# Key halves stacked by copies within SBUF, and batch 0's values moved into the first normalisation

**Trace summary.** The page is one execution under the profiler, slowest core; times in us unless marked ns, Lnnn a source line. Parts: engine busy times, 40 slices in busy tenths (PEclk is TensorE's granted clock), DMA queues, the critical chain, the costliest instruction groups (busy, mean ns, idle before and its releaser), DMA issues.

```text
span 951.3 us, 35522 instructions
## 1 busy us (share of the span) xinstructions
PE 826.9 (87%) x15910; PEld 563.9 (59%) x15910; DVE 506.4 (53%) x812; ACT 493.2 (52%) x552; POOL 91.9 (10%) x70
## 2 busy tenths in 40 slices
PE   6799999999899989999999899969656669977977
PEld 2457677667577677677677576735212245456466
DVE  3765744544535535535445445247699663354564
ACT  2156677767667667677667677823300122241522
POOL 2000000000000000000000000000256420000000
PEclk9999999999999999999999999989797799997989
DMA  7588587887796895896887797301100000000001
GB/s 201 134 261 192 128 193 174 174 183 169 152 196 150 170 193 140 177 206 148 165 186 174 156 194 166 93 3 42 26 0 0 0 1 1 0 1 1 0 1 45
DMA packets 88400, 109.31 MB, mean 115 GB/s; under 512 B 10048, under 2 KB 83776, under 8 KB 88000
## 3 DMA queue, kind: packets, MB, share of 16 engines
q1 hardware_dynamic: 88256, 107.09, 50.3%
HBM read 78.20 MB, written 27.28 MB: 111 GB/s over the span
## 4 chain that ended last, share of the span: by engine, by line
PE 71%; DVE 19%; issue 6%; DMA 2%; ACT 1%; DVEq 0%; SPq 0%; ACTq 0%
PE PS L452 17%; PE PS L367 11%; PE PS L488 11%; PE PS L357 10%; DVE arena L1223 4%; PE PS L244 4%; DVE arena L1215 3%; DVE arena L377 2%; DVE arena L379 2%; PE PS L684 2%; PE PS L252 2%; DMA arena<-ctx_t 2%; PE PS L231 2%; PE PS L425 2%; PE PS L933 1%
## 5 line engine op out<-in xcount | busy, mean ns | idle before, releaser
L527 ACT ACTIVATE arena<-PS 128x1024 f32<-128x1024 f32 (+1 forms) x416 | 403.0, 1021 | 195.3 <-PE PS L488 195.1
L452 PE MATMUL PS<-arena 128*32 128x128 f32 x6656 | 234.9, 274 | 15.1 <-issue 15.1
L452 PEld LDWEIGHTS PS<-arena 128*32 128x32 f32 x6656 | 191.8, 110 | 62.0 <-issue 52.4
L415 DVE COPY arena<-PS 128x512 f32<-128x512 f32 (+1 forms) x128 | 74.1, 589 | 185.0 <-PE PS L367 185.0
L488 PE MATMUL PS<-arena 64*128 64x128 f16 (+1 forms) x3328 | 137.1, 220 | 10.2 <-issue 7.3
L488 PEld LDWEIGHTS PS<-arena 64*128 64x128 f16 (+1 forms) x3328 | 98.4, 97 | 53.4 <-issue 31.1
L377 DVE TENSOR_SCALAR arena<-PS,WA 128x512 f16<-128x512 f32 (+1 forms) x128 | 81.0, 633 | 92.2 <-PE PS L357 92.0
L367 PE MATMUL PS<-WA,arena 96*32 96x128 f32 (+1 forms) x3264 | 116.5, 277 | 7.7 <-issue 5.3
L357 PE MATMUL PS<-arena,WA 96*32 96x512 f32 (+1 forms) x1024 | 110.3, 523 | 11.2 <-DMA arena<-ctx_t 8.1
L367 PEld LDWEIGHTS PS<-WA,arena 96*32 96x32 f32 (+1 forms) x3264 | 84.3, 109 | 22.9 <-issue 7.2
L432 POOL TENSOR_TENSOR arena<-arena,WA 128x512 f16<-128x512 f32 x32 | 33.3, 1041 | 555.5 <-PE PS L452 528.6
(11 more groups left out here) (181 smaller groups left out, 702.9 us busy)
## 6 DMA issues: line engine op xcount, KB each, us to landing
arena<-k_turn SPq DMA_DIRECT2D x256, 128.0 KB, 4.1
arena<-ctx_t SPq DMA_DIRECT2D x32, 600.4 KB, 6.2
arena<-k_turn SPq DMA_DIRECT2D x128, 144.2 KB, 4.1
k_turn<-arena SPq DMA_DIRECT2D x128, 128.0 KB, 3.0
k_turn<-arena SPq DMA_DIRECT2D x64, 144.2 KB, 2.9
WB<-w_b SPq DMA_DIRECT2D x1, 3402.5 KB, 13.9
arena<-arena SPq DMA_DIRECT2D x12, 128.0 KB, 2.4
X<-x_t SPq DMA_DIRECT2D x1, 1024.0 KB, 8.8
```

What stands on the lines that cost most here:

```text
L415: return V.tensor_copy(v_sb[u][0:rows, 4 * g:4 * g + n, :, 0:16], ps[0:rows, bank, 0:n * P].rearrange("p (n h m) -> p n h m", n=n, h=PAIRS))
L452: mm = PE.matmul(ps[32 * c:32 * c + 32, 4 + u, r * P:(r + 1) * P], v_sb[u][0:rows, i, h, :], p_sb[buf][0:rows, h * P:(h + 1) * P], start=( ...
L527: A.activation(p_sb[P_RING[NB * u + i]][0:rows, :].rearrange("p (a n) -> p a n", a=2), ps[0:rows, 2 * par:2 * par + 2, :], ACT.Exp, scale= ...
```

**Timings so far.**

- time, median of 3: 956.04 us (954.43 to 959.81)
- the profiled execution's own time: 953.09 us
- its span in the profile: 951.3 us
- TensorE busy: 826.9 us (87%)
- VectorE busy: 506.4 us (53%)
- ScalarE busy: 493.2 us (52%)
- DMA packets of the hardware queue: 88256, 107.09 MB, 50.3% of 16 engines' span
- HBM read, written: 78.20 MB, 27.28 MB
- mean granted TensorE clock: 0.953

**Task.**

```python
x = x + xattn(layernorm(x), ctx_768, ...)
x = x + attn(layernorm(x), ...)
x = x + ffn(layernorm(x), ...)

def xattn(query, key_value, Wq, bq, Wk, bk, Wv, bv, Wo, bo):
    q = (query @ Wq + bq).reshape(B, Nq, H, D).transpose(0, 2, 1, 3)
    k = (key_value @ Wk + bk).reshape(B, Nkv, H, D).transpose(0, 2, 1, 3)
    v = (key_value @ Wv + bv).reshape(B, Nkv, H, D).transpose(0, 2, 1, 3)
    attn = softmax(clip(einsum('bhqd,bhkd->bhqk', q, k) * D ** -0.5, -1e4, 1e4))
    return einsum('bhqk,bhkd->bqhd', attn, v).reshape(B, Nq, C) @ Wo + bo
```

**Change tried.** The DRAM tensor and its stores are gone. Each of the four copies of a piece goes straight from k_parts to k_stack within SBUF, to every fourth partition; k_parts has two buffers, one for each batch of a pair, and rows of keys are padded to 13 x 128 columns. The host lays out the query weights and masks to match. Batch 0's value units become units 4 to 7 (two between the centring and the means of the first normalisation, two between its variance and its spreading back), the queries units 8 to 11, and the first two scores stand ahead of key units 14 and 15.

```diff
-K_COPIES = 4
+K_LOADS = 4
+ROW = 13 * P
+EDGE = 32
-K_STORES = 2
...
+        k_parts1 = sb("k_parts1", [P, 2 * EDGE + 2 * ROW], F16)[:, 2 * EDGE:]
...
-        ctx_sb = [carve(NKV)[0:CKV, :] for _ in range(2)]
-        k_parts = halves(2 * NKV).rearrange("p (a k) -> p a k", a=2)
+        ctx_sb = [carve(ROW)[0:CKV, 0:NKV] for _ in range(2)]
+        k_parts = [halves(2 * ROW).rearrange("p (a k) -> p a k", a=2),
+                   k_parts1.rearrange("p (a k) -> p a k", a=2)]
...
-        k_turn = nc.dram_tensor("k_turn", (2, 2, 2, 64, NKV), F16).ap()
...
-        def norm_pe(pe, tag, src_ready, between=None):
+        def norm_pe(pe, tag, src_ready, between=None, ahead=None):
...
+            if ahead is not None:
+                ahead()
             for c in range(NC):
                 pe.wait_ge(s["norm_squared"], base(tag) + c + 1)
                 mm = mean_of(square, c, kind, 4)
...
-                dve.wait_ge(k_stored[c], stacked)
+                dve.wait_ge(k_stacked[u][c], stacked)
...
-        def store_keys(queue, u, piece):
-            c, k0, k1 = K_PIECES[piece]
-            for half in range(2):
-                queue.dma_start(k_turn[u, half].rearrange("a p k -> p a k")[:, :, k0:k1],
-                                k_parts[64 * half:64 * half + 64, :, k0:k1]).then_inc(k_stored[piece], 16)
         def stack_keys(queue, u, piece):
             c, k0, k1 = K_PIECES[piece]
-            for half in range(2):
-                rows = k_turn[u, half].rearrange("a (x g) k -> (a x) g k", g=4)[:, :, k0:k1]
-                for c in range(2):
-                    at = 64 * half + 32 * c
-                    queue.dma_start(k_stack[u][at:at + 32, :, k0:k1], rows).then_inc(k_stacked[piece], 16)
+            for a in range(2):
+                for copy in range(2):
+                    queue.dma_start(k_stack[u][2 * copy + a::4, :, k0:k1], k_parts[u][:, a, k0:k1])\
+                        .then_inc(k_stacked[u][piece], 16)
...
                 for u in range(2):
-                    for piece, (c, k0, k1) in enumerate(K_PIECES):
-                        sp.wait_ge(s["turn_out"], turn(j, 4 + 4 * u + c) + 3)
-                        store_keys(nc.sync, u, piece)
                     if u == 1 and not last:
                         sp.wait_ge(s["turn_ps"], turn(j, 15) + 1)
                         load_context(2 * j + 4, 0)
-                    for piece in range(3):
-                        sp.wait_ge(k_stored[piece], 16 * K_STORES * (2 * j + 3 + u))
+                    for piece, (c, k0, k1) in enumerate(K_PIECES):
+                        sp.wait_ge(s["turn_out"], turn(j, 4 + 4 * u + c) + 3)
                         if piece == 0:
                             sp.wait_ge(s["score_ps"], NB * (2 * j + 1 + u))
                         stack_keys(nc.sync, u, piece)
...
-            norm_pe(pe, "norm1", lambda c: pe.wait_ge(s["x_in"], 16))
+            norm_pe(pe, "norm1", lambda c: pe.wait_ge(s["x_in"], 16),
+                    between=lambda: first_values((6, 7)), ahead=lambda: first_values((4, 5)))
             pe.wait_ge(*norm_ready("norm1", 0))
-            for i in range(4, 8):
-                pe.wait_ge(s["turn_out"], i + 1)
-                pe_queries(0, i - 4, 6 + i % 2).then_inc(s["turn_ps"], 1)
             for i in range(8, 12):
                 pe.wait_ge(s["turn_out"], i + 1)
-                pe_values(0, i - 8, 6 + i % 2).then_inc(s["turn_ps"], 1)
+                pe_queries(0, i - 8, 6 + i % 2).then_inc(s["turn_ps"], 1)
             pe.wait_ge(ctx_in[1], 16)
-            for i in range(12, AHEAD):
-                pe.wait_ge(s["turn_out"], i + 1)
-                pe_keys(1, i - 12, 6 + i % 2).then_inc(s["turn_ps"], 1)
+            for i in (12, 13):
+                next_keys(i)
             pe.wait_ge(*norm_ready("norm1", NC - 1))
             pe.wait_ge(s["ones_set"], 2)
             for i in range(2):
                 pe_scores(pe, 0, 0, i)
+            for i in (14, 15):
+                next_keys(i)
             pe_body(pe, 0, first=True)
```

More of the change, by code:

```diff
@@ L109, in sem @@
             return stack.enter_context(nc.semaphore(name))
+        arena = sb("arena", [P, 14 * TOK])
+        k_parts1 = sb("k_parts1", [P, 2 * EDGE + 2 * ROW], F16)[:, 2 * EDGE:]
         WA = sb("WA", [P, WIDTHS[0]])
@@ L115, in perceiver @@
         AT = sb("AT", [P, TOK])
-        arena = sb("arena", [P, 14 * TOK])
         small = sb("small", [P, 1024])
@@ L138, in chunk @@
             return buf[:, c * CH:(c + 1) * CH]
-        used = [0]
+        used = [EDGE]
         def carve(cols):
@@ L148, in halves @@
             return carve(cols // 2).bitcast(F16)
-        ctx_sb = [carve(NKV)[0:CKV, :] for _ in range(2)]
-        k_parts = halves(2 * NKV).rearrange("p (a k) -> p a k", a=2)
+        ctx_sb = [carve(ROW)[0:CKV, 0:NKV] for _ in range(2)]
+        k_parts = [halves(2 * ROW).rearrange("p (a k) -> p a k", a=2),
+                   k_parts1.rearrange("p (a k) -> p a k", a=2)]
         k_stack0 = used[0]
-        k_stack = [halves(4 * NKV).rearrange("p (g k) -> p g k", g=4) for _ in range(2)]
+        k_stack = [halves(4 * ROW).rearrange("p (g k) -> p g k", g=4) for _ in range(2)]
         k_stack1 = used[0]
@@ L180, in perceiver @@
         gq_sb = small[:, 128:128 + NQ]
-        q_back = k_parts[:, 0, 0:4 * P]
+        q_back = k_parts[0][:, 0, 0:4 * P]
         row_neg = small[:, 258:259]
@@ L200, in perceiver @@
         ctx_in = [sem("ctx_in0"), sem("ctx_in1")]
-        k_stored = [sem("k_stored0"), sem("k_stored1"), sem("k_stored2")]
-        k_stacked = [sem("k_stacked0"), sem("k_stacked1"), sem("k_stacked2")]
+        k_stacked = [[sem("k_stacked%d%d" % (u, piece)) for piece in range(3)] for u in range(2)]
         PE, V, A, G = nc.tensor, nc.vector, nc.scalar, nc.gpsimd
@@ L275, in norm_act, with norm_dve @@
             A.activation(stat[0][:, 0:n], ps[:, 4, 0:n], ACT.Sqrt, bias=eps[:, 0:1]).then_inc(s["norm_root"], 1)
-        def norm_dve(dve, tag, between=None):
+        def norm_dve(dve, tag, between=None, ahead=None):
             src, dst, centred, square, kind = NORMS[tag]
@@ L369, in pe_values, with dve_keys @@
             return mm
-        def dve_keys(dve, c, bank, stacked, high):
+        def dve_keys(dve, u, c, bank, stacked, high):
             k0, n = KCH[c]
-            hi, lo = k_parts[:, 0, k0:k0 + n], k_parts[:, 1, k0:k0 + n]
+            hi, lo = k_parts[u][:, 0, k0:k0 + n], k_parts[u][:, 1, k0:k0 + n]
             if stacked is not None and c < 3:
-                dve.wait_ge(k_stored[c], stacked)
+                dve.wait_ge(k_stacked[u][c], stacked)
             V.tensor_scalar(hi, ps[:, bank, 0:n], bias("x_bk"), None, ALU.add).then_inc(s["k_high"], 1)
@@ L444, in pe_pv @@
             if i == 0:
-                values = turn(j, 3) if u else turn(j - 1, 15) if j else AHEAD - 5
+                values = turn(j, 3) if u else turn(j - 1, 15) if j else AHEAD - 9
                 pe.wait_ge(s["turn_out"], values + 3)
@@ L481, in pe_scores @@
             if i in (0, 4, 8):
-                pe.wait_ge(k_stacked[i // 4], 16 * K_COPIES * (b + 1))
+                pe.wait_ge(k_stacked[u][i // 4], 16 * K_LOADS * ((b - u) // 2 + 1))
             pe.wait_ge(s["exp_done"], n + 1)
@@ L553, in dve_turn @@
                 b = 2 * j + 2 + u
-                dve_keys(dve, c, bank, 16 * K_STORES * b, 4 * b + c + 1)
+                dve_keys(dve, u, c, bank, 16 * K_LOADS * (j + 1), 4 * b + c + 1)
             else:
@@ L756, in _ @@
                 sp.wait_ge(s["turn_out"], c + 1 + 2)
-                store_keys(nc.sync, 0, piece)
-            for piece in range(3):
-                sp.wait_ge(k_stored[piece], 16 * K_STORES)
                 stack_keys(nc.sync, 0, piece)
@@ L764, in _ @@
                 sp.wait_ge(s["turn_out"], AHEAD - 4 + c + 1 + 2)
-                store_keys(nc.sync, 1, piece)
                 if piece == 0:
-                    sp.wait_ge(s["turn_ps"], AHEAD - 4)
+                    sp.wait_ge(s["turn_ps"], AHEAD - 8)
                     sp.dma_start(ctx_sb[0], ctx_t[2, :, :]).then_inc(ctx_in[0], 16)
-            for piece in range(3):
-                sp.wait_ge(k_stored[piece], 2 * 16 * K_STORES)
                 stack_keys(nc.sync, 1, piece)
@@ L826, in q_turn @@
                     q_blocks(2 * j + u, u).then_inc(s["q_ready"], 1)
-            pool.wait_ge(s["turn_out"], 8 + 2)
+            pool.wait_ge(s["turn_out"], 12 + 2)
             with pool.Fori(0, HALF // NC) as j:
@@ L867, in _, with first_values, next_keys @@
                 pe_keys(0, i, 6 + i % 2).then_inc(s["turn_ps"], 1)
-            norm_pe(pe, "norm1", lambda c: pe.wait_ge(s["x_in"], 16))
+            def first_values(units):
+                for i in units:
+                    pe.wait_ge(s["turn_out"], i + 1)
+                    pe_values(0, i - 4, 6 + i % 2).then_inc(s["turn_ps"], 1)
+            def next_keys(i):
+                pe.wait_ge(s["turn_out"], i + 1)
```

(33 more changed lines are left out.)

**Predicted.** The prediction took TensorE to bound the loop, and VectorE and TensorE in turns the prologue. From 956 us it took 4 us for the prologue and 6 us for the loop: 946 us, range 935 to 955.

**After the run.** Run time went down by 4.9%.

| | before | after |
|---|---|---|
| time, median | 957.35 us (954.43 to 959.81, 4 runs) | 910.77 us (908.06 to 912.29, 4 runs) |
| the profiled execution's own time, its span | 953.09, 951.3 us | 908.06, 906.3 us |
| TensorE busy | 826.9 us (87%) | 808.5 us (89%) |
| hardware queue's packets, MB, share of 16 engines | 88256, 107.09, 50.3% | 60608, 80.85, 28.5% |
| HBM read, written | 78.20, 27.28 MB | 25.73, 1.05 MB |

The ratio is 0.9512, 95% interval 0.9471 to 0.9552: 4.9% faster, 46.6 us by the medians. The prediction's range ended at 935 us. In three sets of runs the kernel before took 957.35, 954.39 and 952.39 us by the medians; a difference of a few microseconds between kernels of different sets is within that drift.

A forecast was written before the change was run, and what follows sets the result against it.

The forecast's parts named there:

- the prologue: Ahead of the loop: moving the value units and the first scores saves about 4 us in sum.
- the term for the loop: Loop over pairs: without the stores, a fifth to a third of some 25 us comes back, about 6 us.
- The rival that the prediction named for a slower kernel: Loop: copies to every fourth partition land later, pauses double in some pairs, adding some 12 us: 964 us; slower 0.05.
- The stores and the turn through DRAM: Loop: the turn's latency is worth nothing directly; dropping 192 store transfers of 128 and 144 KB gives about 6 us.
- the means: Prologue, first normalisation: behind two value units of about 1.08 us, the means begin about 2.1 us later.
- batch 1's keys: Prologue: moving the value units from between queries and next keys gives 4.4 - 2.1 = 2.3 us.
- from there to the first product: Prologue: scores ahead of key units 14 and 15 remove the pause up to 43.28 us, about 2 us.
- The price of a pause: Loop: TensorE stands still about 2 us, about once a pair, where DMA engines are full; some 25 us counted.

**Why the kernel became 46.6 us faster, and where the prediction went wrong.**

The forecast was 946 us (935 to 955), with 4 us from the prologue and 6 us from the loop; 910.77 us were measured, against 957.35 us before. The sign was right, the size was 46.6 us where 10 were forecast, and nearly all of the miss is in the loop, which became 39.4 us shorter.

**The main cause is the partitions that the stacking writes.** Before, each of the four transfers of a piece filled a block of 32 neighbouring partitions; now each writes every fourth of all 128. With this put into the kernel before, the turn through DRAM and all its stores kept, it took 926.8 us against 952.4: 25.6 us, more than half of the gain. In the changed kernel with the turn through DRAM put back, going back to blocks (and to the stores' old shape) cost 18 us (937.9 against 919.9). In the kernel before, the loads that fill the stack landed in 3.3 us instead of 4.1, and a packet took 71.7 ns instead of 84.5 on average. The Trainium skill, "SBUF — State Buffer", section "Door 1: The DMA port swizzle", has a transfer's bandwidth depend on how many of 16 ports its partitions reach; by its mapping a block such as 0 to 31 reaches eight and every fourth of 128 reaches all. The sign agrees with the two runs; neither shows a port. The order in which DRAM is read changed along with the partitions in both runs and wasn't tried apart.

**How that reaches the end.** TensorE is the limit of the loop and doesn't wait for keys. It waits for its own instructions. Its pauses lie multiples of 127.3 matmuls apart, and each ends 2.2 to 3.2 us behind the start of a 16.4 KB packet of the instruction queue; the same one was 2.09 us long before and 0.51 after. Before, the data's packets filled the engines around a context load (share 1.09 from 345 to 357 us), and the block came late. After, the like stretch has a share of 0.69. That the instruction packet waits among the data's is read from these times; no run moved the instruction packets alone. Over a stretch of the same 13700 matmuls, which took 537.0 us before and 498.0 after, pauses over 0.15 us went from 28.5 us to 4.4, and clock that TensorE wasn't granted from 6.8 us to nothing: 30.9 of 39.0 us.

**The step that failed** is the term for the loop. The prediction held that dropping the stores leaves the overlap of the context load with the twelve stacking copies, where the pause falls, and so expected only a fifth to a third of some 25 us of pauses back, 6 us. The loop gave 39.4 us. The overlap was rightly found to be the place of the pause, and it is still there. But the sum has no term for how long the engines are full in it, and that fell: a packet took 84.5 ns on average before and 61.8 after, and 24 of the 28.5 us of pauses went. The rival that the prediction named for a slower kernel was this same detail, each copy writing every fourth partition, from an SBUF source; it had the sign the wrong way round for the partitions.

**The stores and the turn through DRAM**, which the prediction thought the gain of the loop, are worth 9.1 us: with the turn put back alone the kernel took 919.9 us. With only the stores put back, read by nobody though the copies wait for them, it took 926.0 us, more than with both, and why is open. Its pauses were up to 3.0 us long at a mean DMA share of 0.57 from 60 to 560 us, so that mean doesn't set them. Both runs also move the copies behind the stores in SyncE's queue.

**The prologue** was forecast at 4 us. In the traces the first product with values moved from 47.06 to 41.88 us, 5.2 us: the means began 1.5 us later, where 2.1 were allowed, batch 1's keys began 3.0 us earlier where 2.3 were forecast, and from there to the first product another 2.2 us went where 2 were forecast. With the old prologue put back into the changed kernel that product stood at 46.23 us, so 4.4 us are the prologue's own, as forecast; the kernel took 913.2 us, 2.5 us more, with ranges that overlap.

**The price of a pause** was also low: the 25 us are near the standstill alone (28.5 us), without the clock behind it (6.8 us). Before, the granted clock was 0.66 in the 4 us from 352 to 356, behind the pause, and 31 matmuls of the value product took 1.63 us; after, at a clock of 1.00, the same 31 took 1.11.

**Not settled:** from the kernel with everything as changed but blocks and the turn through DRAM (937.9 us) to the kernel before (952.4 us) there are 14.5 us, of which the prologue explains 2.5 to 5; with every fourth partition in both kernels the like distance is only 6.9 us (926.8 against 919.9). The padding made no difference with the copies within SBUF (910.9 us with rows of 1601 columns); the second buffer of halves, the new place in SBUF of the region that holds most buffers, and the padding with DRAM as source, weren't tried apart. The other 8 us of the stretch (39.0 less 30.9) are neither pauses nor clock: the matmuls themselves took 9.0 us less and short gaps 1.0 us more. With rows of 1601 columns 3.9 of the 9.0 came back; what the rest is stays open.

**What to carry to other kernels.**

Where a small transfer (128 KB here) goes to a block of neighbouring partitions, try whether the layout lets it write every fourth partition of all 128 instead; the consumers' weights and masks can follow on the host. Where TensorE stands still and the profile calls it "issue", look at the instruction queue's packets and the DMA share around it: an engine that waits for no data may still wait for its instructions behind the data of others. And compare the time of a packet, share over packets, between two kernels; it told here what the counts and bytes did not. It doesn't decide alone: with added stores it was the shortest, 58.4 ns, and the kernel was 15 us slower.

**What the runs showed of the hardware.**

- 128 KB in 32 partitions: 4.1 us to landing into blocks of neighbours, 3.3 us into every fourth, in the kernel before with only the order of the DRAM rows changed along; the 600 KB context loads beside them went from 6.2 to 5.0 us.
- At full engines, half a microsecond moved 112 packets before (from 348.5 us) and 203 after (from 320.5 us).
- While data fills the DMA engines, TensorE may stand still for 2 to 3 us at a border between blocks of instructions, 127.3 matmuls with their weight loads apart here. From a border to the start of the next instruction packet it took 0.6 us where the DMA share was under 0.6, and 2.2 us where it was over 0.9. Of the two levels, 1.2 and 2.4 GHz, TensorE's clock was at the lower one from 352 to 354 us (granted clock 0.50), behind 2.1 us of standstill; behind 0.51 us it stayed at the upper.

  The stretches by busy times, before:

```profile
352.00:354.00 2.00, 2.00 (x42) 1.80 (x41) 0.28 (x1) 1.69 (x2) 0.00 (x0) 0.50 1.10 193
```
